# Sums of the feed-forward weights on VectorE, spread over attention, instead of on GpSimd in three stretches

## The edit

All 36 units are summed on VectorE, 18 during the attention of chunks 0 to 2 and 18 during chunks 4 to 6, at portions spread evenly. The first two sums become one instruction of 128 x 1024 elements, so a unit takes four instructions: two at its portion and two at the next one. The store follows two portions later, and GpSimd fetches the next unit for the same buffers four portions later. GpSimd keeps only the loads; the stretch after attention is gone. The first four ring blocks are loaded one by one at portions 36, 43, 50 and 57 of chunk 7 instead of together.

```diff
-PREP = [(0, m) for m in (4, 7, 10, 13)]
-PREP += [(1, m) for m in (0, 4, 7, 11, 14, 18, 21, 25, 28)]
-PREP += [(2, m) for m in (0, 6)]
+PREP = [(0, 5), (0, 9), (0, 13), (1, 0), (1, 4), (1, 8), (1, 12), (1, 17), (1, 21), (1, 25), (1, 29)]
+PREP += [(2, 1), (2, 4), (2, 8), (2, 13), (2, 17), (2, 22), (2, 26)]
 PREP_EARLY = len(PREP)
...
+PREP += [(g + 4, m) for g, m in PREP]
+UNITS = len(PREP)
+STAGE = ([0, 1, 2] * 4 + [0, 1] * 3) * 2
+RING_AT = {36: 0, 43: 1, 50: 2, 57: 3}
...
+            def add_up(n):
...
+                v.wait_ge(d_pi[b], 32 * (STAGE[:n].count(b) + 1))
+                v.tensor_tensor(pair, first, second, ALU.add).then_inc(S.pre, 1)
+                v.tensor_tensor(lone, first[:, 0, :], first[:, 1, :], ALU.add).then_inc(S.pre, 1)
+
+            def take_off(n):
...
+                v.wait_ge(S.pre, 4 * n + 1)
+                for k in range(2):
+                    v.tensor_tensor(second[:, k, :], second[:, k, :], first[:, 1 - k, :],
+                                    ALU.subtract).then_inc(S.pre, 1)
...
+                    for n_unit in units_at(g, m - first_step(g) // 2, 0):
+                        add_up(n_unit)
+                    for n_unit in units_at(g, m - first_step(g) // 2, 1):
+                        take_off(n_unit)
...
             fetch(0)
...
-                    if (g, m) in PREP:
-                        g_.wait_ge(S.av, max(first_step(g) + 2 * m - 2, 1))
-                        n = PREP.index((g, m))
-                        if n == PREP_EARLY:
+                    if (g, m) in ((0, 4), (0, 7)):
+                        g_.wait_ge(S.av, 2 * m - 2)
+                        fetch(1 if m == 4 else 2)
+                    if (g, m) == (4, 0):
+                        g_.wait_ge(S.av, first_step(4))
+                        for n in range(PREP_EARLY, PREP_EARLY + 3):
                             fetch(n)
-                        if n + 1 not in (PREP_EARLY, PREP_SLOTS):
-                            fetch(n + 1)
-                        add_up(n)
-                        take_off(n)
+                    for n in units_at(g, m, 4):
+                        if refill_of(n) < UNITS and (n < PREP_EARLY) == (refill_of(n) < PREP_EARLY):
+                            fetch(refill_of(n))
...
-            g_.wait_ge(S.d_z2p, 64)
-            fetch(PREP_SLOTS)
-            for n in range(PREP_SLOTS, UNITS):
-                if n + 1 < UNITS and n < PREP_SLOTS + 1:
-                    fetch(n + 1)
-                add_up(n)
-                if n + 1 < UNITS and n >= PREP_SLOTS + 1:
-                    fetch(n + 1)
-                take_off(n)
-                put(g_, n)
...
+                    for unit in units_at(g, m, 2):
+                        put(unit)
+                    if g == NCH - 1 and m in RING_AT:
+                        load_ring(RING_AT[m])
...
-                            stored(y, PREP_SLOTS, 0, 1, 2)
-                            for r in range(4):
-                                load_ring(r)
+                            stored(y, UNITS, 0, 1, 2)
...
-                    if p == 1:
-                        stored(y, PREP_SLOTS + 1 + i, 3 + i % 2)
```

More of the change, by code:

```diff
@@ L390, in build_program @@
     sg = [at("sg%d" % i, [128, 512], F32, (47104, 211968, 214016, 202752)[i]) for i in range(4)]
-    pa = at("pa", [128, 6, 512], BF16, 196608)
-    pc = at("pc", [128, 6, 512], BF16, 204800)
-    pd = at("pd", [128, 2, 512], BF16, 63488)
     yb1 = at("yb1", [128, D], F32, 204800)
@@ L479, in build_program @@
         d_zi = [S.d_zi0, S.d_zi1, S.d_zi2, S.d_zi3]
-        d_pi = [ent(nc.semaphore("d_pi%d" % i)) for i in range(5)]
-        d_po = [ent(nc.semaphore("d_po%d" % i)) for i in range(5)]
+        d_pi = [ent(nc.semaphore("d_pi%d" % i)) for i in range(3)]
+        d_po = [ent(nc.semaphore("d_po%d" % i)) for i in range(3)]
         d_r = [ent(nc.semaphore("d_r%d" % i)) for i in range(4)]
@@ L530, in stored @@
             for b in stages:
-                eng.wait_ge(d_po[b], (48 if b < 3 else 64) * STAGE[:upto].count(b))
+                eng.wait_ge(d_po[b], 48 * STAGE[:upto].count(b))
         def entries_free(eng, c, kind, i):
             if kind in ("k", "v") and c % 4 == 2 and i >= 4:
-                stored(eng, PREP_EARLY if c == 2 else PREP_SLOTS, 2)
+                stored(eng, PREP_EARLY if c == 2 else UNITS, 2)
             elif kind in ("k", "v") and c % 4 == 3:
-                stored(eng, PREP_EARLY if c == 3 else PREP_SLOTS, 0, 1)
+                stored(eng, PREP_EARLY if c == 3 else UNITS, 0, 1)
         def home(n):
@@ L553, in home, with portion, units_at, refill_of @@
                 return kb[:, 18:20, :], kb[:, 20:22, :], vb[:, 24, :], vb[:, 25:27, :]
[L554 to L573, removed]
+            return kb[:, 20:22, :], kb[:, 22:24, :], vb[:, 24, :], vb[:, 25:27, :]
+        def portion(g, m):
+            return sum(len(PORTIONS[h]) for h in range(-1, g)) + m
+        def units_at(g, m, lag):
+            return [n for n, (h, k) in enumerate(PREP) if portion(h, k) + lag == portion(g, m)]
+        def refill_of(n):
+            for k in range(n + 1, UNITS):
+                if STAGE[k] == STAGE[n]:
+                    return k
+            return UNITS
         @block.tensor
@@ L1058, in seed_a @@
                 v.tensor_tensor(bank(q, 3), bank(q, 2), tt[:], ALU.subtract).then_inc(S.sda, 1)
+            def add_up(n):
+                b = STAGE[n]
+                first, second, lone, pair = home(n)
+                v.wait_ge(d_pi[b], 32 * (STAGE[:n].count(b) + 1))
+                v.tensor_tensor(pair, first, second, ALU.add).then_inc(S.pre, 1)
+                v.tensor_tensor(lone, first[:, 0, :], first[:, 1, :], ALU.add).then_inc(S.pre, 1)
+            def take_off(n):
+                first, second, lone, pair = home(n)
+                v.wait_ge(S.pre, 4 * n + 1)
+                for k in range(2):
+                    v.tensor_tensor(second[:, k, :], second[:, k, :], first[:, 1 - k, :],
+                                    ALU.subtract).then_inc(S.pre, 1)
             v.memset(inv[64:128, :], 0.0).then_inc(S.sfo, 1)
@@ L1378, in fetch @@
             def fetch(n):
-                b, u = STAGE[n], UNIT_ORDER[n]
+                b = STAGE[n]
                 stored(g_, n, b)
-                if n == PREP_EARLY:
-                    g_.wait_ge(S.av, first_step(4))
                 for k, to in enumerate(home(n)[0:2]):
                     g_.dma_start(to.rearrange("p a b -> p (a b)"),
[L1387 to L1406, removed]
+                                 dwf[n // 12][n % 12, :, 1024 * k:1024 * k + 1024]).then_inc(d_pi[b], 16)
             def mix_z(c, k):
@@ L1530, in reload, with put @@
                                 src[q]).then_inc(done, 16)
+            def put(n):
+                b = STAGE[n]
+                to = dcw[n, :, :].rearrange("p (a b) -> p a b", a=7)
+                first, second, lone, pair = home(n)
+                lo = {0: 28, 1: 16 if n >= PREP_EARLY else 12, 2: 24}[b]
+                y.wait_ge(S.pre, 4 * (n + 1))
+                y.dma_start(to[:, 0:2, :], first).then_inc(d_po[b], 16)
+                y.dma_start(to[:, 2:4, :], second).then_inc(d_po[b], 16)
+                y.dma_start(to[:, 4:7, :], vb[:, lo:lo + 3, :]).then_inc(d_po[b], 16)
             def load_x(t):
@@ L1580, in _ @@
                 for m in range(len(PORTIONS[g])):
-                    if (g, m - PUT_LAG[g]) in PREP:
-                        put(y, PREP.index((g, m - PUT_LAG[g])))
+                    for unit in units_at(g, m, 2):
+                        put(unit)
+                    if g == NCH - 1 and m in RING_AT:
+                        load_ring(RING_AT[m])
                     for kind, i in ended(g, m):
```

## What the kernel has to compute

```python
x = x + attn(layernorm(x))          # 16 heads of 64, causal softmax, then Wo, residual, layer norm
x = x + ffn(layernorm(x))
# ffn:
wg = w_gate.astype(f32) / 127;  wu = w_up.astype(f32) / 127;  wd = w_down.astype(f32) / 127
h = silu(einsum('bsd,hd->bsh', x, wg)) * einsum('bsd,hd->bsh', x, wu)
return einsum('bsh,dh->bsd', h, wd)
```

## Where the time went without the edit

| what | us |
|---|---|
| time, median of 3 runs (lowest, highest) | 2019.13 (2018.63, 2020.06) |
| the profiled execution: time, span of its slowest core (4) | 2015.12, 2013.6 |
| busy: PE, DVE, ACT, POOL | 1813.8, 1297.1, 997.1, 443.7 |
| PE waiting for DVE pb L1096, 100 to 400 us | 29.8 (12 waits, longest 8.4) |
| the same, 400 to 500 us (no unit is summed) | 0.7 (2 waits) |
| the same, 500 to 800 us | 14.6 (8 waits, longest 3.0) |
| PE waiting for DMA fw<-cw, 1200 to 1400 us | 18.7 (6 waits, longest 5.2) |
| PE busy of 20 us: 1220 to 1240, 1240 to 1260, 1260 to 1280, 1280 to 1300 | 20.00, 10.59, 14.99, 18.15 |
| granted PE clock in the same four | 1.00, 0.79, 0.70, 1.00 |
| PE busy, 82 to 88, 88 to 94, 94 to 102 us | 5.72, 5.30, 7.27 |

### One profiled run, no edit

One profiled execution on the slowest core, in us unless ns is written; L12 is line 12 of the kernel. 1 busy time (PEld: TensorE's weight loads), 2 busy tenths in 40 slices (PEclk: granted clock), 3 DMA queues, 4 the chain that ended last, 5 costly groups with the idle time before them and its releaser, 6 DMA issues.

```text
span 2013.6 us, 50518 instructions; the slowest of 8 cores (1988.7 to 2013.6 us)
## 1 busy us (share of the span) xinstructions
PE 1813.8 (90%) x17826; PEld 769.2 (38%) x17826; DVE 1297.1 (64%) x2174; ACT 997.1 (50%) x1459; POOL 443.7 (22%) x474
## 2 busy tenths in 40 slices
PE   5886889999987887999789898899999999999998
PEld 2332333433433333333223343344444444444443
DVE  3556965846688795673377766466567566766565
ACT  2364668888844666889783423223131323323131
POOL 2174530000043543000130346150005100150000
PEclk9998999999998999999899999899999999999999
DMA  9677561412456665120225558758174944668162
GB/s 168 119 165 211 160 189 34 130 31 66 122 148 178 177 167 169 34 97 12 90 96 188 183 182 248 239 186 292 37 268 145 305 151 162 203 204 281 48 228 84
DMA packets 115187, 311.99 MB, mean 155 GB/s; under 512 B 12992, under 2 KB 41920, under 8 KB 114944
## 3 DMA queue, kind: packets, MB, share of 16 engines
q1 hardware_dynamic: 88416, 241.02, 35.6%
q0 software_dynamic: 26528, 67.74, 15.5%
HBM read 253.49 MB, written 81.26 MB: 166 GB/s over the span
## 4 chain that ended last, share of the span: by engine, by line
PE 59%; DVE 12%; DMA 11%; issue 8%; ACT 5%; POOL 3%; SPq 1%; DVEq 0%; ACTq 0%; POOLq 0%
PE s L771 17%; PE p L771 17%; PE p L598 13%; PE s L681 5%; ACT pb L1307 4%; PE p L701 4%; DMA fw<-cw 3%; DVE small L854 3%; PE p L714 2%; DVE pb L1096 2%; DMA kb<-wg 1%; DMA xin<-x 1%; DVE yb L938 1%; DMA pc<-wd 1%; DMA cw<-pc 1%
## 5 line engine op out<-in xcount | busy, mean ns | idle before, releaser
L1307 ACT ACTIVATE pb<-s,small 128x1024 bf16<-128x1024 f32 (+3 forms) x640 | 594.1, 984 | 193.9 <-PE s L681 190.2
L771 PE MATMUL s<-z,fw 128*128 128x512 bf16 x1400 | 318.9, 384 | 16.4 <-DMA fw<-cw 11.3
L771 PE MATMUL p<-z,fw 128*128 128x512 bf16 x1288 | 295.6, 383 | 14.0 <-DMA fw<-cw 12.0
L701 PE MATMUL p<-pb,vb 128*32 128x512 bf16 (+3 forms) x2560 | 194.8, 359 | 71.8 <-DVE pb L1096 59.6
L681 PE MATMUL s<-qb,kb 64*128 64x512 bf16 (+3 forms) x1280 | 204.5, 359 | 20.9 <-ACT pb L1307 17.2
L771 PEld LDWEIGHTS s<-z,fw 128*128 128x128 bf16 x1400 | 136.8, 99 | 189.5 <-issue 32.4
L771 PEld LDWEIGHTS p<-z,fw 128*128 128x128 bf16 x1288 | 126.0, 99 | 171.9 <-issue 25.9
L771 PE MATMUL p<-dw,hb 128*128 128x512 bf16 x672 | 153.3, 379 | 8.2 <-ACT tt L1317 3.7
L771 PE MATMUL s<-dw,hb 128*128 128x512 bf16 x672 | 150.2, 379 | 6.2 <-DVE s L1116 6.2
L1413 POOL TENSOR_TENSOR z<-z 128x512 bf16<-128x512 bf16 x16 | 18.6, 1163 | 586.3 <-DVE z L902 586.2
L598 PE MATMUL p<-zt,wk_s 128*32 128x512 bf16 x2048 | 136.7, 392 | 11.4 <-DVE qb L914 4.4
(11 more groups left out here) (122 smaller groups left out, 2386.4 us busy)
## 6 DMA issues: line engine op xcount, KB each, us to landing
fw<-cw SPq DMA_DIRECT2D x96, 896.0 KB, 6.8
dw<-cw SPq DMA_DIRECT2D x48, 896.0 KB, 9.0
xr<-x SPq DMA_DIRECT2D x34, 512.0 KB, 5.1
xt<-x POOLq DMA_DIRECT2D x32, 512.0 KB, 11.5
cw<-kb SPq DMA_DIRECT2D x60, 256.0 KB, 3.8
xin<-x SPq DMA_DIRECT2D x29, 512.0 KB, 4.8
x<-xr SPq DMA_DIRECT2D x28, 512.0 KB, 3.3
o<-xt POOLq DMA_DIRECT2D x24, 512.0 KB, 3.9
```

The source lines that it names most:

```text
L701: pe.matmul(p4[r, off:off + w], vb[:, ve, hc:hc + 32], pb[t % NPB][:, j // 2, 0:w], start=(tau == 0), stop=end, tile_position=(0, 32 * j), ...
L771: last = pe.matmul(out, left, right, start=(opens and x == 0), stop=(x == hi - 1), skip_group_check=True)
L1307: a.activation(pb[step % NPB][:, :, 0:w], spair[step % 2][:, :, 0:w], ACT.Exp, bias=bias[g % 2][:, pr:pr + 1], scale=0.125).then_inc(S.ex, 1)
```

## Measured

The kernel now needs 3.5% less time.

The changed kernel takes 1947.93 us (median of 4 runs, 1941.14 to 1956.08) against 2019.03 us (2018.63 to 2020.06): a ratio of 0.965, 95% interval 0.961 to 0.969, or 71 us less. The forecast was 1987 us, range 1962 to 2010.

A forecast was written before the change was run, and what follows sets the result against it. TensorE was taken to set the feed-forward pace, and to wait in attention for VectorE's masks, held by GpSimd's sums. 2019 - 22 (feed-forward) - 20 (attention) + 10 (first wait) = 1987 us, range 1962 to 2010.

The forecast's parts named there:

- The feed-forward part: From 1240 to 1300 us: TensorE's waits for ring blocks and the slow clock after them go, some 22 us won.
- Attention: Chunks' attention: mask multiplies no longer last until GpSimd's sums end, against 70 us of sums on VectorE; 20 us won on balance.
- The 44 us: Attention stretches with GpSimd sums: TensorE waited 44 us for VectorE's mask multiplies, most of which was to go.
- VectorE's load rising by 70 us: Attention: VectorE gets 36 units near 2 us each, 70 us of work on an engine about 70 to 78% busy.
- The wait for unit 0: Chunk 0, portion 5: VectorE waits from near 83 us for data landing at 102 us, and TensorE with it; 10 us lost.
- The ring's single loads: Chunk 7: loading the first four ring blocks one by one was called worth little, with no time counted.

## Afterwards

### Why the forecast was right in direction and too small

- **The main cause of the 71 us.** There are two, and each has a run that shows it. GpSimd no longer sums beside attention, where its sums had held up VectorE's masks, squares and norms: 35 us in chunks 1 to 6, of 63 us by the stages' medians. And the last six weight units, which GpSimd had summed after attention, no longer come too late for phase 1: 29 us. With all sums put back on GpSimd at the very places of the change, the kernel took 1985.1 us instead of 1947.9. Chunks 1 to 6 took 45 us more, so the first gain hangs on the engine that adds; phase 1 took the same 111.6 us, so the second hangs only on when the units are made.

- **The feed-forward part: step right, size near.** I expected 22 us, from TensorE's waits for ring blocks (the weight units that SyncE's queue loads) and from the slow clock behind them. Phase 1 gained 29.2 us by the median of the cores; phases 0 and 2 gave 3.0 back, and no run here shows why. The 22 us came from core 4, which had lost least: its phase 1 took 135.2 us, the other seven's 137.6 to 142.4. The reason was only half told. With the six late units' loads taken out of the ring's queue, the waits for ring blocks vanished, but TensorE waited 12.6 us for those units and phase 1 still took 129.0 us.

- **Attention: the step that failed in size.** The forecast was that most of 44 us of TensorE's waits for masks go and that VectorE's added 70 us of sums take some of it back, 20 us won on balance. The added work was well sized (69.5 us), but the balance was 35. With the sums cut to one column, chunks 1 to 6 took 19 us less than in the changed kernel, so VectorE's sums cost 19 and what went with GpSimd's was 35 + 19 = 54 us. Most of that did not come from the masks. By the medians of the cores, TensorE's waits for masks in chunks 1 to 6 were 27 us before, 16 in the changed kernel and 8 with the sums cut; its waits for VectorE's other results were 33, 15 and 11 us; and its mean granted clock there was 0.973, 0.985 and 0.993, which is an estimated 17, 10 and 5 us lost (its busy time times what the clock lacked of 1). So of the 54 us about 19 are masks, 22 are other results of VectorE and 12 the slow clock behind the waits. The last two I had put at nothing in attention. The 44 us were too much for the masks: they were read on core 4, which had 37 us of such waits in these chunks where the other cores had 24 to 28, and some 8 of the 44 lay in chunk 0.

- **Where VectorE's time came from.** VectorE's other instructions were held as well: layer norm outputs of 1127 ns that take 862, squares of 516 that take 420. Averaged over the cores, VectorE's older instructions got 72 us shorter; the masks are 36 of these, and the other 36 I had not priced. So where I had VectorE's load rising by 70 us, it did not rise.

- **What the Trainium skill says of it.** In the Trainium skill, the page SBUF — State Buffer, section Who interferes with whom, says that a VectorE instruction with two inputs in SBUF contends with a GpSimd instruction that reads SBUF. The trace agrees in which instructions suffer: masks and squares, two inputs in SBUF, went from 440 to 286 and from 516 to 420 ns, while the multiply of attention's output `an`, with one input in PSUM, stayed at 678 ns. The Trainium skill's page SBUF — State Buffer, section SBUF: two separate sides, says that whichever of the two starts first has the SBUF ports that they share for its whole instruction, and the other is blocked. The trace differs from this, as far as its spans of GpSimd, which are rough, can tell: of the 186 masks of before that took over 0.6 us, 72 were held through two or three GpSimd sums in a row, and 33 had started before the first of the sums, by up to 0.55 us.

- **The wait for unit 0: step right, size near, with a gain beside it missed.** VectorE meets the first unit's sum before its data has landed; I counted 10 us lost. VectorE did stand 16.6 us and TensorE 17.4 us, from 85 us on. With the sums on GpSimd, and so no such wait, chunk 0 took 8.9 us less than in the changed kernel: part was made up, as forecast. Against the kernel before, chunk 0 lost only 4.7 us, as it gained 4 us that I had not forecast: with the sums on GpSimd it took 136.7 us where the kernel before took 140.9.

- **The ring's single loads: step wrong.** I had called it worth little that the four first ring blocks are loaded one by one. It was 7 us: chunk 7 took 149.5 instead of 156.4 us, and 158.3 with the four loads put back together. Loaded together, they held up the reads of z2, the feed-forward part's input, which VectorE transposes ahead of its next masks. The chain of waits of before had shown it, with a read of z2 of 11.51 us at 983.74 us, which I passed over.

The four differences point the same way: 15 us in chunks 1 to 6, 7 in chunk 7, 5 in chunk 0 and 4 in the phases. Together they take the forecast's 32 us to the 63 of the stages' medians; the slowest core's time, which is what is timed, fell by 71. So the range, 1962 to 2010, missed.

### What to carry to other kernels

Look at the longest and the median duration of an instruction, not at its mean alone: a mask of 0.28 us that sometimes takes 4 is being held by another engine, and the work that holds it may cost less on the busier engine: at the same places in chunks 1 to 6 the sums cost about 19 us on VectorE and 45 + 19 = 64 us on GpSimd. When such a hold is priced, count every instruction that got longer, not only those that one wait names, and the slow clock behind the waits. An engine's sums may also be late for what they feed; take the whole way from fetch to use, not the queue that happens to wait.

### What the hardware showed unexpectedly

A VectorE instruction held by GpSimd was often not let in between two GpSimd instructions that followed each other: of the 186 masks of before that took over 0.6 us, 114 outlasted one GpSimd instruction, 20 two and 52 three, and with all sums on GpSimd one of 6.10 us outlasted four. The gaps between GpSimd's sums there were near zero. But 58 of the 114 ended about 0.15 us after a sum although the next had already begun, so some are let in; what decides it, no run here shows. The 33 that had started before the first sum did so while GpSimd issued a load; the 159 masks beside such issues alone took at most 0.29 us. GpSimd itself lost little: its sums of 128 x 512 elements took 1.16 to 1.31 us by line before, in attention, and 1.15 to 1.21 us in the six units after it.
